# Score matmuls that wait for half a PSUM buffer, and a tighter fence between tiles

### What is the reference?

```python
qkv = (x @ w_qkv).reshape(b, s, 3, 16, 64)
scores = einsum('bihd,bjhd->bhij', q, k) / 8
allowed = (j <= i) & (j > i - 128)
attn = softmax(where(allowed, scores, -inf))
out = einsum('bhij,bjhd->bihd', attn, v) @ w_out
# x = x + attn(layernorm(x)); x = x + ffn(layernorm(x))
def bitlinear(x, W, b):
    w_scale = clip(mean(abs(W)), EPS); Wq = clip(round(W / w_scale), -1, 1) * w_scale
    x_scale = clip(max(abs(x), -1), EPS); xq = round(x * 127 / x_scale) * x_scale / 127
    return einsum('bnd,hd->bnh', xq, Wq) + b
ffn = bitlinear(gelu(bitlinear(x, W1, b1)), W2, b2)   # 1024 -> 4096 -> 1024
```

### What does the change do?

Two things. First, the score matmuls of groups 2 and 3 no longer wait, before their first matmul, for the last exponential of the group that used the PSUM buffer before (the general release mark of the buffer). The first half (heads 0 and 1 of the group) waits for that group's exponential number 1, the second half for number 3. Groups 0 and 1 keep the old wait. Second, the fence at the start of tile t waits for the others' end of tile t-2, where it waited for the end of tile t-3, and it begins with t = 2 instead of 3.

```diff
         def fence(gt):
-            if gt < 3:
+            if gt < 2:
                 return
             for ek in ("pe", "dve", "act", "pool"):
-                waits = [(ENG_SEM[o], eng_end[o][gt - 2])
+                waits = [(ENG_SEM[o], eng_end[o][gt - 1])
                          for o in ("pe", "dve", "act", "pool") if o != ek]
                 op(ek, None, waits=waits)
...
             pfk = "A" if g % 2 == 0 else "B"
+            pev = ms[("expv", t, g - 2)] if g >= 2 else None
             w0 = [(sA, ms[("qT", t)]), (sA, ms[("kT", t)]),
-                  psum_free[pfk], (dC, ms["consts_ld"])]
+                  (dC, ms["consts_ld"])]
+            if pev is None:
+                w0.append(psum_free[pfk])
             pv = None
-            first = True
             for half in range(2):
-                wh = w0
+                first = True
+                wh = list(w0) if half == 0 else []
+                if pev is not None:
+                    wh.append((sA, pev[half * 2 + 1]))
                 for hh in (half * 2, half * 2 + 1):
                     h = 4 * g + hh
                     for kt, slot in ((0, prv), (1, par)):
```

### What does the profiler show before the change?

One profiled execution on the slowest core, in us unless ns is written; L12 is line 12 of the kernel. 1 busy time (PEld: TensorE's weight loads), 2 busy tenths in 40 slices (PEclk: granted clock), 3 DMA queues, 4 the chain that ended last, 5 costly groups with the idle time before them and its releaser, 6 DMA issues.

```text
span 3077.7 us, 40317 instructions; the slowest of 8 cores (3066.6 to 3077.7 us)
## 1 busy us (share of the span) xinstructions
PE 2246.2 (73%) x13196; PEld 1082.2 (35%) x13196; DVE 1961.3 (64%) x3711; ACT 1069.8 (35%) x2064; POOL 32.2 (1%) x36
## 2 busy tenths in 40 slices
PE   0376777777766676767674888888888888888887
PEld 0133334333333333333332333333333333333333
DVE  1245545554556666666665777777777777877775
ACT  1345545554544444444442222222222222222221
POOL 0000000000000000000000000000000000000000
PEclk9977787778777777777776999999999999999999
DMA  4222222212212111223234100000000000000000
GB/s 154 96 76 80 67 71 69 83 62 76 66 55 69 61 64 62 73 79 87 80 85 131 58 23 19 28 28 28 19 23 28 28 28 16 27 28 28 28 14 21
DMA packets 94339, 170.65 MB, mean 55 GB/s; under 512 B 41138, under 2 KB 41394, under 8 KB 93619
## 3 DMA queue, kind: packets, MB, share of 16 engines
q1 hardware_dynamic: 84480, 125.86, 13.2%
q10 hardware_dynamic: 5044, 25.44, 2.4%
q0 software_dynamic: 4608, 16.78, 1.3%
HBM read 126.09 MB, written 41.95 MB: 55 GB/s over the span
## 4 chain that ended last, share of the span: by engine, by line
PE 60%; ACT 13%; DVE 11%; issue 7%; DMA 7%; ACTq 0%; DVEq 0%; SPq 0%; POOLq 0%
PE psC L1196 16%; PE psA L987 8%; PE psB L987 8%; PE psA L559 6%; ACT hqT L1179 4%; PE psC L790 4%; PE psB L559 4%; DMA xin<-xc 3%; ACT probsT L748 3%; DVE wqch L430 2%; ACT probs L686 2%; DMA wstgB<-wqkv 2%; ACT qT L612 1%; PE psA L979 1%; DVE sgnA L421 1%
## 5 line engine op out<-in xcount | busy, mean ns | idle before, releaser
L1196 PE MATMUL psC<-W2qT,hqT 128*128 128x512 bf16 x2048 | 484.7, 388 | 121.5 <-ACT hqT L1179 121.5
L1196 PEld LDWEIGHTS psC<-W2qT,hqT 128*128 128x128 bf16 x2048 | 191.2, 99 | 365.4 <-issue 168.0
L1011 DVE TENSOR_REDUCE cells<-h_sb 128x1 f32<-128x1024 f32 x128 | 150.2, 1213 | 175.7 <-ACT h_sb L1004 175.7
L987 PE MATMUL psA<-W1qT,xqT 128*128 128x512 bf16 x1024 | 255.3, 394 | 0.0
L987 PE MATMUL psB<-W1qT,xqT 128*128 128x512 bf16 x1024 | 243.2, 380 | 0.0
L766 PE MATMUL psC<-probsT,v_hist 128*64 128x128 bf16 x1024 | 75.2, 288 | 181.3 <-ACT probsT L748 181.3
L959 DVE TENSOR_TENSOR tib<-t1a,tfb 128x1024 f32<-128x1024 f32 x160 | 196.0, 1225 | 17.0 <-DVE tfb L958 0.5
L577 DVE CAST k_sb<-psB 128x1024 bf16<-128x1024 f32 x32 | 39.2, 1225 | 245.7 <-PE psB L559 245.7
L1179 ACT ACTIVATE hqT<-psD 128x1024 bf16<-128x1024 bf16 x64 | 65.6, 1025 | 325.3 <-PE psD L1169 325.3
L1179 ACT ACTIVATE hqT<-psF 128x1024 bf16<-128x1024 bf16 x64 | 65.6, 1025 | 325.3 <-PE psF L1169 325.3
L559 PE MATMUL psA<-wqkv_sb,xlnT 128*128 128x512 bf16 x512 | 177.6, 523 | 1.4 <-ACT xlnT L543 1.4
(11 more groups left out here) (159 smaller groups left out, 3749.9 us busy)
## 6 DMA issues: line engine op xcount, KB each, us to landing
wstage<-w SPq DMA_DIRECT2D x256, 256.0 KB, 2.9
xin<-xc SPq DMA_DIRECT2D x32, 512.0 KB, 4.3
x1sp<-x1b SPq DMA_DIRECT2D x32, 512.0 KB, 2.9
y<-outbuf POOLq DMA_DIRECT2D x32, 512.0 KB, 4.2
x1b<-x1sp SPq DMA_DIRECT2D x22, 512.0 KB, 3.3
w2td<-w2st SPq DMA_DIRECT2D x64, 128.0 KB, 2.0
W2qT<-w2td ACTq DMA_DIRECT2D x4, 2048.0 KB, 14.1
wstgA<-wqkv ACTq DMA_DIRECT2D x8, 768.0 KB, 4.5
```

The source lines that it names most:

```text
L987: e.matmul(out=p[:, nn * 512:(nn + 1) * 512], lhsT=xqT[:, cc * 128:(cc + 1) * 128], rhs=W1qT[:, cc * HF + jj * 1024 + nn * 512: cc * HF + ...
L1011: op("dve", lambda e, jj=j, c=cl: e.tensor_reduce(out=c[:, FH + jj:FH + jj + 1], in_=h_sb[:, jj * 1024:(jj + 1) * 1024], axis=AX.X, op=ALU ...
L1196: pv = op("pe", lambda e, nn=n, kk=k: e.matmul(out=psC[:, nn * 512:(nn + 1) * 512], lhsT=hqT[:, kk * 128:(kk + 1) * 128], rhs=W2qT[:, kk * ...
```

### What were the times without the change?

| what | value |
|---|---|
| time, median of 2 runs | 3077.77 us (3077.11 to 3078.42) |
| the profiled execution, its time / its span | 3079.27 us / 3077.7 us |
| spans of the eight cores | 3066.6 to 3077.7 us |
| granted clock of the eight cores, share of full speed | 0.858 to 0.861 |
| PE busy | 2246.2 us (73%) |
| DVE busy | 1961.3 us (64%) |
| ACT busy | 1069.8 us (35%) |
| chain that ended last: PE / ACT / DVE / issue / DMA | 60% / 13% / 11% / 7% / 7% |

### Faster or slower?

The changed kernel takes 3071.82 us (median of 40 runs, 3065.67 to 3093.59) against 3079.04 us for the kernel before, measured beside it. The two medians lie 7.2 us apart. The profiled execution spans 3069.8 us on its slowest core, core 2; before it was 3077.7 us on core 5. The medians of the two dies went from 3071.3 and 3070.1 us to 3064.1 and 3061.3 us. It is at clock 0.858 before and 0.861 after.

What follows compares the result with a forecast made beforehand. The prediction had VectorE feeding all that follows in the attention stage; its waits of 5.9 and 2.5 us, 8.4 together, with ScalarE's possible 3 us and a little taken back, gave 3070 us, 8 less than 3078, range 3055 to 3080.

Steps and rivals of the forecast that it cites:

- TensorE starts group 2 about 0.9 us sooner in a tile: Attention stage, 32 tiles: the first half of group 2 needs only the second exponential, so starts some 0.9 us sooner.
- most of that is lost behind: After the group 2 scores: probsT copy at most 0.58 us earlier; VectorE waits for these scores by only 0.18 us.
- The gain is what VectorE waits for these scores: VectorE's waits over the kernel, 5.9 us for psA and 2.5 us for psB, sum to 8.4 us.
- ScalarE may add up to 3 us in the early tiles: Early attention tiles: ScalarE may bring up to 3 us beyond the 8.4 us of VectorE waits.
- Group 3 has no such wait on its buffer, psB: Attention tiles: group 3 on psB has no wait like TensorE's 3.56 us idle before group 2 in the shown tile.
- The fences cost nothing: Tile starts: fences ask for tile t-2 rather than t-3, which data dependencies ask already, so no cost.
- The clock: Q projection: the granted clock could stay low longer, about 3110 us, or come back sooner, 3040 us.
- The feared slow case: Q projection: waits cut earlier TensorE work into pieces, clock stays low; one more slow microsecond a tile, about 3110 us.
- the fast one of 38 us: The clock could also come back sooner, for 3040 us against 3078.

### Why was the prediction right, and what it left out?

The main cause of the 8.3 us: VectorE no longer stands idle before the second maxima (the row maxima over the second half of a group's scores), since the scores of group 2 come sooner, and so everything behind it, up to the Q projection of the next tile, starts sooner. The score change alone, with the old fence, gives a ratio of 0.9973 (0.9964 to 0.9983), the fence change alone 1.0001 (0.9992 to 1.0010). VectorE's waits there fall from 8.4 to 0.8 us, and on core 5 the Q projections of 30 tiles, counted from the residual addition (x1b) before each, start 9.6 us sooner in all.

- **TensorE starts group 2 about 0.9 us sooner in a tile, and most of that is lost behind.** Right. TensorE's wait for the exponentials shrank from 3.56 to 2.64 us in one tile that was followed, and from 120.1 to 94.2 us on core 5 in all; of these 25.9 us 8.3 us reached the end. With the first half released by the third exponential, TensorE waits 105.1 us where it waits 94.2 us in the changed kernel and 120.1 before, and the ratio is the same, 0.9971 (0.9962 to 0.9981). So the size is set by the engines behind, not by TensorE.
- **The gain is what VectorE waits for these scores, 5.9 and 2.5 us, 8.4 us together.** Right in place and size: 7.6 of the 8.4 us are gone. That VectorE sets the pace there was argued, and is now shown: one 0.675 us reduction more in a tile starts the Q projections 18.8 us later over 30 tiles and costs 11.5 us; two of them give a ratio of 1.0061 (1.0035 to 1.0087). Leaving out two of the four normalizations of group 1 (about 0.66 us a tile) gives 0.9918 (0.9887 to 0.9950).
- **ScalarE may add up to 3 us in the early tiles.** The size fits, the cause is inferred. On core 5 the Q projections of the first 15 tiles start 6.7 us sooner, where 5.1 us of VectorE waits are gone; those of the last 15 start 2.9 us sooner, where 2.5 us are gone. That leaves 1.6 and 0.4 us for something else. ScalarE's idle time before its copies of the transposed probabilities (probsT) fell from 9.7 to 0.8 us in the first 15 tiles, but also from 24.5 to 16.2 us in the last 15, where hardly anything is left over. So this idle time isn't worth its size as VectorE's was. With two normalizations of group 1 left out, each half of the tiles has 9.9 us less VectorE work, and the Q projections start another 3.0 us sooner in the first half and 5.5 us in the second. VectorE alone doesn't set the pace there, then; which engine sets the rest wasn't tested.
- **Group 3 has no such wait on its buffer, psB.** Right as far as the trace goes: TensorE shows no wait for psB before the change. The new condition of group 3 wasn't tried alone; that VectorE's 2.5 us of waits for psB vanish because all before group 3 is sooner is an inference.
- **The fences cost nothing, since data dependencies already ask what they ask.** Right: with the new fence alone the ratio is 1.0001 (0.9992 to 1.0010), and the waits followed are as before (TensorE 119.8 us, VectorE 5.7 and 2.5 us).
- **The clock.** The prediction named it only as a risk, with no term in the sum. It took a part of the gain: on core 5, 3.0 of the 9.6 us head start are spent in the projections. The Q projections lost 1.3 us in all, because most of them start sooner without the clock rising as much sooner, and so have more of their matmuls at 1.2 GHz. The K projections lost 1.7 us, all in tile 15, where the clock fell again. So the sum met the measurement partly by luck. On core 5 it was made up of 7.6 us of VectorE waits, 2.0 us of head start beyond them, 3.0 us lost in the projections and 1.9 us gained in the last tile, which has no Q projection behind it: 8.5 us, where the prediction had 8.4 us from VectorE's waits alone. The feared slow case, one slow microsecond more in every tile, didn't come. Nor did the fast one of 38 us, for which the prediction gave no working; in tile 6 the clock did return about 2 us sooner in the projection and gave 1.67 us, but in tile 5 a head start of 0.52 us was eaten whole by a longer projection.

One theory formed on the way fell: that late tiles are pinned at 51.2 us by the clock, so that small VectorE changes cost nothing there. It holds for single tiles (51.19 us changed, 51.20 with one reduction more, 51.21 with two, while the projection shrinks from 5.92 over 5.45 to 4.87 us), but the total still moved by 11.5 us for the first reduction and about 15 us more for the second, where each adds at least 19 us of work (32 x 0.6). Why the Q projection's end stays put in some tiles and jumps in others was not separated further: no run kept TensorE's clock high throughout.

### What carries over to other kernels?

Releasing half a buffer sooner is worth what the engine that sets the pace behind it was idle for it, not the idle time of the engine that you release. Find that engine first, by giving it a little more work: here VectorE's 7.6 us of vanished waits came near the 8.3 us, while TensorE waited 25.9 us less and ScalarE, before its probsT copies, 17.2 us less. Before a stretch that begins at the low clock, count on neither the full head start nor an even one. As means of the eight cores, the 30 tiles took 0.60 to 0.67 of the shift of the projections' start in three kernels (6.8 us for 10.3, 11.1 for 18.6, 25.0 for 37.1), and 1.5 times the shift (11.3 us for 7.3) in the one with less VectorE work. Judge by the sum over many tiles, since a single one may show nothing or several times its share. A fence whose condition the data dependencies already imply can be left as it is.

### What did the runs show of the hardware?

- The rise of the clock doesn't follow the start of the work one for one. Over neighbouring tiles of the changed kernel (5 and 6, core 5) the same 16 matmuls of the Q projection took 6.24 and 4.77 us, started 24.47 and 24.48 us after the residual addition.
- An added 0.675 us of VectorE work per tile can leave the length of a tile unchanged to 0.01 us (51.19 and 51.20 us) in tile 28: the Q projection started 0.48 us later and took 0.47 us less (5.45 in place of 5.92 us), with more of its matmuls at the higher clock.
- An earlier rise of the clock can be followed by a fall: in tile 15 of the changed kernel, core 5, it rose at 826.9 us, 2.4 us into the Q projection. TensorE was busy 1.3 us of the four from 829 to 833 us, the clock fell at 833.7 us, and the K projection took 5.31 us in place of 3.63. Before the change it rose 4.7 us into the Q projection of this tile and was still up through the K projection.
